# Learned-scorer blocks moved into the query stage, query weights loaded by halves, and attention products issued one step late

## Chip, cores and metric

The kernel runs on all 8 cores of one Trainium2 chip, with no exchange between them: core c computes batch row c mod 4, and of its 16 token tiles of 128 the even or the odd ones. The time is the device time of the slowest core in microseconds.

## What is computed

```python
xn = layernorm(x)                                  # x: 4 x 2048 x 4096
q = xn @ wq;  k = xn @ wk;  v = xn @ wv            # 32 query heads, one key/value head, causal
att = softmax(q k^T / sqrt(128)) v @ wo
# feed-forward side branch on xn
query = xn @ Wq.T; rq = query @ Wr.T; rk = aux_keys @ Wr.T
w = softmax(...) over the 8 best of 1024 slots     # router
aux = (w @ aux_values) @ Wvd.T @ Wvu.T
learned = gelu(xn @ Wu1.T + bu1) @ Wu2.T + bu2     # 1024 hidden units: the "learned scorer"
norm_var = log1p(var(xn)) / mean over ALL tokens of log1p(var(xn))
u = clip(0.5 * norm_var + 2.5 * sigmoid(learned), 0, 5)
gate = sigmoid(w1 * clip((u - .5) / 1.5, 0, 1) + bias), zeroed under .05
out = x + att + xn + gate * aux
```

## The kernel before

Every core owns 1024 query tokens. The matrices are cut into 32 chunks of 128 along the 4096 axis; a "block" is 64 matmuls of 128x512 (32 chunks, two token halves `th`) accumulated into two PSUM banks. Code is written in program order; each engine runs its own instructions strictly in that order, and semaphores carry what it waits for: `sc.tok("sp")` is all that TensorE has signalled so far, `"sv"` VectorE, `"sa"` ScalarE, `"d_..."` one DMA counter each. `bar()` makes every engine wait for the others.

- **`p_a`** (from L537) streams the core's own batch row and makes the K and V tiles and token statistics. **`p_own`** (L787) loads the own tokens into `big_a`, subtracts the mean, and does the router. Its last part (from `p_lr`) is the learned scorer: 8 blocks `uc`, each a 1 MB weight load `wub` (one buffer, L1061, on GpSimd's queue), 64 matmuls into `p_l`, a chain on VectorE and ScalarE that makes GELU (L1084 to L1124: eleven operations on VectorE, with an exponential between), and two matmuls into `p_lr` (L1133) that wait for that chain. TensorE has nothing else to do while the chain runs.
- **`p_b`** (L1158) is the query projection: 32 blocks. Weights are 1 MB a block in two buffers `wqb`, results in four PSUM banks `p_qp`, scaled into `q_bf` by VectorE (L1198). The load of block b+2 waits on GpSimd's queue for block b's matmuls:

```python
            def _g(gq, blk=blk, p=p):
                if blk >= 2:
                    sc.wait(gq, "POOL", wq_cons[blk - 2])
                sc.inc(gq.dma_start(out=wqb[p].ap(), in_=self.dt["wq_t"].ap()[blk]),
                       "d_wq%d" % p, 16)
```

- **feeds** (`feed_init`, `feed_step`, L147 to L255): the mean of log1p(var) needs all four batch rows, so 48 foreign tiles are "fed" between other work: 32 matmuls of the tile with itself into `p_st`, a diagonal sum on VectorE (L198, L201), 32 matmuls with a column of ones, a few single-column operations, then the 1 MB load of the tile after the next (L166), which waits for the second set of matmuls. `p_b` has a feed after every second block (16), `p_c` after each half head until all are done (32, so in the first 16 heads). A feed's first matmul waits for everything that VectorE has been given so far.
- **`p_c`** (L1217) is attention. For each head h: a prologue that bounds the scores (square of q L1313, two matmuls with ones L1321 each copied to SBUF L1329, a maximum L1335, a square root by two small ScalarE operations, a broadcast L1363, L1370); then for each half `qh` (8 chunk products for the first, 16 for the second): scores into the two buffers `p_pr` (L1395, mask L1400), exponentials of two chunks at a time into `PT_bf` (ScalarE, L1417), and, when the last exponential of the half is there, the products with V into `p_av` (L1434) and with ones into `p_sum` (L1439). VectorE then divides (reciprocal L1449, 3.36 us; product L1454), and a feed may follow.
- **`p_d`** (L1469) is the output projection, 32 blocks. The change does not touch it.

## Time and profile before

| | us |
|---|---|
| median of the two timed runs (3744.67 and 3902.75) | 3823.71 |
| profiled execution, own time | 3784.68 |
| its span, slowest core (core 3) | 3783.1 |
| spans of the eight cores | 3727.4 to 3783.1 |
| mean granted TensorE clock, cores 0 to 3 / 4 to 7 | 0.743 / 0.754 |

The stages of core 3 by the profile: K/V and statistics until about 395, own tokens and router until 814, learned scorer until 1098, query projection until 1711, attention until 3140, gate and first broadcasts until 3211, output projection until 3783. TensorE is busy 62% of the span, VectorE 26%, ScalarE 10%, GpSimd 9%. "Granted clock" is the share of 2.4 GHz that the chip let TensorE have; 0.5 is its lower level, 1.2 GHz. A duration of one matmul contains its latency, so the rate is read from 64 matmuls together.

### The profile page before, as it was taken

To read this page: it belongs to the slowest core of one execution; us is meant where nothing else is said; L and a number is where in the kernel's file an instruction comes from. 1 tells how busy PE (TensorE), PEld (TensorE's weight loads), DVE (VectorE), ACT (ScalarE), POOL (GpSimd) and SP (SyncE) were. 2 spreads that over 40 slices of the span, in tenths; PEclk is the share of its full clock that TensorE was granted. 3 is DMA by queue.
4 is the path that set the end of the run, shared out by engine and by line. 5 is a ranking of instruction groups with operands and counts; after the bars stand their busy time and mean duration, and the time that the engine had idled before them with its cause. 6 is when DMAs were issued, how large, how long until landed. Compare 5 with 4: busy or idle time off the path is not lost.

```text
span 3783.1 us, 33463 instructions; the slowest of 8 cores (3727.4 to 3783.1 us)
## 1 busy us (share of the span) xinstructions
PE 2345.6 (62%) x13650; PEld 1194.3 (32%) x13650; DVE 976.1 (26%) x1623; ACT 394.9 (10%) x661; POOL 336.0 (9%) x309
## 2 busy tenths in 40 slices
PE   3554335445439988995565555555556554888887
PEld 2444112112114444442333333333222221333333
DVE  2333140334431011112223222223333334111111
ACT  0000000000000000001221222122323320000000
POOL 0000012000000000000000000000000000344443
PEclk8666555557768899985666666666777775999998
DMA  4222525011134454541222212120000002354554
GB/s 69 45 52 38 86 42 80 1 22 24 32 56 75 83 89 87 101 78 28 40 38 37 42 34 45 34 45 0 1 1 0 1 0 56 89 126 119 124 121 100
DMA packets 40333, 202.73 MB, mean 54 GB/s; under 512 B 5301, under 2 KB 9526, under 8 KB 22134
## 3 DMA queue, kind: packets, MB, share of 16 engines
q0 software_dynamic: 29984, 166.35, 25.3%
q1 hardware_dynamic: 10198, 34.23, 2.3%
q8 instruction: 111, 1.82, 0.2%
q14 instruction: 40, 0.33, 0.0%
HBM read 350.12 MB, written 16.78 MB: 97 GB/s over the span
## 4 chain that ended last, share of the span: by engine, by line
PE 48%; DVE 22%; DMA 10%; ACT 8%; issue 7%; POOL 3%; another core or an unknown queue 1%; DVEq 1%; ACTq 0%; SPq 0%; POOLq 0%
PE p_qp L384 10%; PE p_wo L384 7%; ACT PT_bf L1417 6%; PE p_st L384 5%; PE p_av L1434 5%; DVE rsb L1449 4%; PE p_sum L1439 4%; DMA wqb<-wq_t 4%; DMA wob<-wo_t 4%; PE p_l L384 3%; PE p_pr L1395 2%; DVE xkv L715 2%; DMA wvdb<-wvdT 2%; PE p_k L384 1%; DVE t_f L1116 1%
## 5 line engine op out<-in xcount | busy, mean ns | idle before, releaser
L384 PE MATMUL p_qp<-big_a,wqb 128*128 128x512 bf16 x2048 | 493.9, 407 | 32.1 <-DMA wqb<-wq_t 32.1
L384 PE MATMUL p_wo<-big_a,wob 128*128 128x512 bf16 x2048 | 458.9, 386 | 66.4 <-DMA wob<-wo_t 47.2
L1449 DVE RECIPROCAL rsb<-p_sum 128x512 f32<-128x512 f32 x64 | 214.9, 3358 | 674.6 <-PE p_sum L1439 674.6
L1417 ACT ACTIVATE PT_bf<-p_pr,negmg_col 128x1024 bf16<-128x1024 f32 (+3 forms) x384 | 323.3, 897 | 195.3 <-PE p_pr L1400 112.9
L1395 PE MATMUL p_pr<-q_bf,K_bf 128*128 128x512 bf16 (+3 forms) x768 | 266.7, 424 | 122.3 <-ACT PT_bf L1417 108.7
L384 PEld LDWEIGHTS p_qp<-big_a,wqb 128*128 128x128 bf16 x2048 | 209.5, 103 | 308.7 <-issue 169.2
L384 PEld LDWEIGHTS p_wo<-big_a,wob 128*128 128x128 bf16 x2048 | 201.0, 99 | 325.3 <-issue 98.0
L384 PE MATMUL p_st<-f_xkv 128*128 128x128 bf16 x1536 | 144.7, 280 | 165.7 <-DVE big_a L1454 141.0
L1434 PE MATMUL p_av<-PT_bf,V_bf 128*128 128x512 bf16 (+3 forms) x768 | 188.1, 411 | 48.1 <-ACT PT_bf L1417 48.1
L384 PEld LDWEIGHTS p_st<-f_xkv 128*128 128x128 bf16 x1536 | 135.2, 130 | 178.4 <-issue 178.4
L1395 PEld LDWEIGHTS p_pr<-q_bf,K_bf 128*128 128x128 bf16 x768 | 80.2, 113 | 283.8 <-issue 272.8
L1198 DVE TENSOR_TENSOR q_bf<-p_qp,u_own_b 128x512 bf16<-128x512 f32 x64 | 41.2, 686 | 467.9 <-PE p_qp L384 467.9
L1439 PE MATMUL p_sum<-PT_bf,ones_mat_b 128*128 128x512 bf16 (+3 forms) x768 | 155.3, 358 | 0.0
L166 POOL DMA_DIRECT2D f_xkv<-x_all_t x48 | 25.4, 529 | 1238.7 <-PE p_st L384 1001.1
L1321 PE MATMUL p_nm<-q_bf,ones_mat_b 128*128 128x512 bf16 x64 | 37.4, 585 | 156.5 <-DVE q_bf L1313 126.7
L384 PE MATMUL p_l<-big_a,wub 128*128 128x512 bf16 x512 | 128.3, 418 | 9.2 <-DMA wub<-wu1T_t 9.2
L1400 PE MATMUL p_pr<-masks_sb,eye_b 128*128 128x128 bf16 x512 | 133.5, 276 | 0.0
L1434 PEld LDWEIGHTS p_av<-PT_bf,V_bf 128*128 128x128 bf16 x768 | 84.8, 116 | 152.3 <-issue 118.6
L230 ACT ACTIVATE f_cols<-f_cols 128x1 f32<-128x1 f32 x48 | 9.7, 203 | 1110.8 <-DVE f_cols L223 1110.8
L384 PE MATMUL p_k<-xkv,wkv_sb 128*128 128x128 bf16 x512 | 56.0, 307 | 81.2 <-DVE xkv L715 81.2
L1577 POOL TENSOR_TENSOR outst<-xfb,u_b 128x1024 f32<-128x1024 f32 x32 | 74.8, 2336 | 353.4 <-DVE auxg L1567 353.4
L1593 DVE TENSOR_TENSOR outst<-outst,p_wo 128x512 f32<-128x512 f32 x64 | 41.1, 684 | 246.4 <-POOL outst L1583 246.4
(205 smaller groups left out, 1951.3 us busy)
## 6 DMA issues: line engine op xcount, KB each, us to landing
f_xkv<-x_all_t POOLq DMA_DIRECT2D x48, 1024.0 KB, 8.0
wqb<-wq_t POOLq DMA_DIRECT2D x32, 1024.0 KB, 11.9
wob<-wo_t POOLq DMA_DIRECT2D x32, 1024.0 KB, 9.6
xkv<-x_all_t POOLq DMA_DIRECT2D x16, 1024.0 KB, 9.2
xfb<-xmT SPq DMA_DIRECT2D x32, 512.0 KB, 9.5
outT<-outst SPq DMA_DIRECT2D x32, 512.0 KB, 8.7
big_a<-xm_t POOLq DMA_DIRECT2D x1, 8192.0 KB, 58.3
avb<-avT POOLq DMA_DIRECT2D x32, 256.0 KB, 3.6
```

Source lines behind the costliest of these rows:

```text
L384: m = t.matmul(out_ap, l, r, start=(i == 0), stop=(i == n - 1))
L715: sc.inc(v.tensor_tensor(xkv[p][:, :, :], xkv[p][:, :, :], m_sl, ALU.subtract), "sv", 1)
L1116: sc.inc(v.reciprocal(t1_f[:, :], t2_f[:, :]), "sv", 1)
L1198: sc.inc(v.tensor_tensor(self.q_bf[:, blk, 512 * th:512 * (th + 1)], p_qp[2 * p + th][:, :], self.u_own_b[:, 512 * th:512 * (th + 1)], ALU ...
L1395: m = t.matmul(psl, self.K_bf[:, 128 * c:128 * (c + 1)], self.q_bf[:, h, qo:qo + wdt], start=True, stop=(not has_mask))
L1400: m = t.matmul(p_pair[par][:, 512 * ci:512 * ci + 128], self.eye_b[:, :], self.masks_sb[:, js, c % 2, :], start=False, stop=True)
L1417: sc.inc(a.activation(dst, src, AF.Exp, scale=S_ATT, bias=negmg_col[:, :]), "sa", 1)
L1434: t.matmul(p_av[:, qo - base:512], self.V_bf[:, c, :], PT_bf[:, off[c]:off[c] + wdt], start=(i == 0), stop=(i == n - 1))
L1439: m = t.matmul(p_sum[:, qo - base:512], self.ones_mat_b[:, :], PT_bf[:, off[c]:off[c] + wdt], start=(i == 0), stop=(i == n - 1))
L1449: sc.inc(v.reciprocal(rsb[:, :], p_sum[:, :]), "sv", 1)
L1577: sc.inc(g.tensor_tensor(outst[p][:, :], xfb[p][:, :], self.u1_b[:, :], ALU.mult), "sg", 1)
L1593: sc.inc(v.tensor_tensor(outst[p][:, sl], outst[p][:, sl], p_wo[2 * p + th][:, :], ALU.add), "sv", 1)
```

## The change

1. `p_own` ends with the router. The learned scorer is now `wu1_init`, `wu1_step` and `wu1_finish`: `p_b` loads the first `wub`, does one step after every fourth query block and copies the result at its end. One barrier goes. The GELU chain is shorter: it uses gelu = z * 1/(1+exp(-2y)) directly, so two of the VectorE operations after the reciprocal go, and z*z, the polynomial and their product are written in bf16 instead of f32.
2. Query weights come in halves of 16 chunks (512 KB) into two half-size buffers, and there are two PSUM banks instead of four. The loop is chunk outermost, token half inside. Half buffers of block b+1 wait for the end of block b.
3. Attention keeps one half head pending: the scores and exponentials of a half are issued before the products (`emit_av`) of the half before. `PT_bf` becomes two buffers. The scores' buffers are now waited for across halves.
4. In the prologue the two copies become maxima of 512 straight from PSUM, and the maximum over 1024 becomes one of two numbers.
5. The constant `sel32_f`, which nothing read, and its load go.

```diff
     def p_b(self):
-        wqb = [self.sbx("wqb0", (128, 32, 128), BF16),
-               self.sbx("wqb1", (128, 32, 128), BF16)]
-        p_qp = [self.psx("p_qp%d" % i, [128, 512]) for i in range(4)]
+        wqb = [self.sbx("wqb0", (128, 16, 128), BF16),
+               self.sbx("wqb1", (128, 16, 128), BF16)]
+        p_qp = [self.psx("p_qp%d" % i, [128, 512]) for i in range(2)]
+        wq_cons = [None] * 64
+        self.wu1_init()
+        def load(hb):
+            blk, hf = divmod(hb, 2)
+            p = hb % 2
+            def _g(gq, hb=hb, blk=blk, hf=hf, p=p):
+                if hb >= 2:
+                    sc.wait(gq, "POOL", wq_cons[hb - 2])
+                sc.inc(gq.dma_start(
+                    out=wqb[p].ap(),
+                    in_=self.dt["wq_t"].ap()[blk][:, 16 * hf:16 * (hf + 1), :]),
+                    "d_wq%d" % p, 16)
...
         for blk in range(32):
+            def _t(t, blk=blk):
+                sc.wait(t, "PE", self.xm_tok)
+                if blk >= 1:
+                    sc.wait(t, "PE", wq_evac[blk - 1])
+                for hf in range(2):
+                    pb = (2 * blk + hf) % 2
+                    sc.wait(t, "PE", ("d_wq%d" % pb, 16 * (blk + 1)))
+                    for ci in range(16):
+                        c = 16 * hf + ci
+                        for th in range(2):
+                            m = t.matmul(
+                                p_qp[th][:, :], wqb[pb][:, ci, :],
+                                big[:, c, 512 * th:512 * (th + 1)],
+                                start=(c == 0), stop=(c == 31))
+                sc.inc(m, "sp", 1)
+                wq_cons[2 * blk] = sc.tok("sp")
+                wq_cons[2 * blk + 1] = sc.tok("sp")
...
             if blk % 2 == 0:
                 self.feed_step()
-            if blk + 2 < 32:
-                load(blk + 2)
+            if blk % 4 == 3:
+                self.wu1_step()
+            for hb in (2 * blk + 2, 2 * blk + 3):
+                if hb < 64:
+                    load(hb)
+        while self.wu1_done < 8:
+            self.wu1_step()
+        self.wu1_finish()
```

The GELU chain inside `wu1_step` (`rf` is f32, `tb` and `z_bf` are bf16), and the attention loop:

```diff
+            sc.inc(v.tensor_tensor(tb[:, :], z_bf[:, :], z_bf[:, :], ALU.mult),
+            sc.inc(v.tensor_scalar(tb[:, :], tb[:, :], 2.0 * GELU_C2,
+                                   2.0 * GELU_C1, ALU.mult, ALU.add), "sv", 1)
+            sc.inc(v.tensor_tensor(tb[:, :], z_bf[:, :], tb[:, :], ALU.mult),
+            sc.inc(a.activation(rf[:, :], tb[:, :], AF.Exp, scale=-1.0), "sa", 1)
+            sc.inc(v.tensor_scalar(rf[:, :], rf[:, :], 1.0, None, ALU.add), "sv", 1)
+            sc.inc(v.reciprocal(rf[:, :], rf[:, :]), "sv", 1)
+            sc.inc(v.tensor_tensor(g_bf[:, :], z_bf[:, :], rf[:, :], ALU.mult),
...
-                        sc.inc(v.tensor_copy(nm_f[0:1, 512 * th2:512 * (th2 + 1)],
-                                             p_nm[0:1, :]), "sv", 1)
+                        sc.inc(v.reduce_max(kcol[0:1, th2:th2 + 1], p_nm[0:1, :],
+                                            axis=AX.X), "sv", 1)
...
-                    sc.inc(v.reduce_max(kcol[0:1, 1:2], nm_f[0:1, :], axis=AX.X),
-                           "sv", 1)
+                    sc.inc(v.tensor_tensor(kcol[0:1, 1:2], kcol[0:1, 0:1],
+                                           kcol[0:1, 1:2], ALU.max), "sv", 1)
...
+                    st = (h, qh, chs, off, sc.tok("sa"), PTb)
+                    if pend is not None:
+                        av_evac = emit_av(pend)
+                    pend = st
+            av_evac = emit_av(pend)
```

GpSimd's queue in the query stage, over one pair of blocks and into the next. `wqb` is the query weights, `f_xkv` a feed's tile, `wub` the learned scorer's weights, `[waits sp]` a wait for TensorE, and the branches only lead from one piece of code to the next. Before:

```order
L166 DMA f_xkv<-x_all_t 128x4096 [waits sp]
L77 UNCONDITIONAL_BRANCH
L1173 DMA wqb<-wq_t 128x4096
L77 UNCONDITIONAL_BRANCH
L1173 DMA wqb<-wq_t 128x4096 [waits sp]
L77 UNCONDITIONAL_BRANCH
L166 DMA f_xkv<-x_all_t 128x4096 [waits sp]
L77 UNCONDITIONAL_BRANCH
L1173 DMA wqb<-wq_t 128x4096
```

The same queue after, from the loads behind a plain block (the second of four) to the first load behind the learned-scorer step:

```order
L1176 DMA wqb<-wq_t 128x2048 [waits sp]
L77 UNCONDITIONAL_BRANCH
L1176 DMA wqb<-wq_t 128x2048
L77 UNCONDITIONAL_BRANCH
L166 DMA f_xkv<-x_all_t 128x4096 [waits sp]
L77 UNCONDITIONAL_BRANCH
L1176 DMA wqb<-wq_t 128x2048
L77 UNCONDITIONAL_BRANCH
L1176 DMA wqb<-wq_t 128x2048
L77 UNCONDITIONAL_BRANCH
L1069 DMA wub<-wu1T_t 128x4096 [waits sp]
```

What moved: a block's weights are asked for by two loads, both behind the end of the block before; behind a feed they come after the feed's own tile. After the learned-scorer step the next two `wqb` loads follow `wub`.

TensorE in the query stage, before, from the end of a feed over two blocks:

```order
L384 MATMUL p_st<-ones_col_b,f_xkv 128x1 [waits sv]
L384 MATMUL p_st<-ones_col_b,f_xkv 128x1 x31
L68 UNCONDITIONAL_BRANCH
L384 MATMUL p_qp<-big_a,wqb 128x512 [waits d_wq1]
L384 MATMUL p_qp<-big_a,wqb 128x512 x63
L68 UNCONDITIONAL_BRANCH
L384 MATMUL p_qp<-big_a,wqb 128x512 [waits d_wq0]
L384 MATMUL p_qp<-big_a,wqb 128x512 x63
```

TensorE after, around the first learned-scorer step:

```order
L1195 MATMUL p_qp<-big_a,wqb 128x512 [waits d_wq0]
L1195 MATMUL p_qp<-big_a,wqb 128x512 x31
L1195 MATMUL p_qp<-big_a,wqb 128x512 [waits d_wq1]
L1195 MATMUL p_qp<-big_a,wqb 128x512 x31
L68 UNCONDITIONAL_BRANCH
L384 MATMUL p_l<-big_a,wub 128x512 [waits d_wu0,sv]
L384 MATMUL p_l<-big_a,wub 128x512 x63
L68 UNCONDITIONAL_BRANCH
L1140 MATMUL p_lr<-g_bf,wu2c_b 1x512 [waits sv]
L1140 MATMUL p_lr<-g_bf,wu2c_b 1x512
L68 UNCONDITIONAL_BRANCH
L1195 MATMUL p_qp<-big_a,wqb 128x512 [waits d_wq0]
```

What moved: a block has a wait at its middle (for the second buffer), and after every fourth block stand a block on `p_l` and the two matmuls on `p_lr` that wait for the GELU chain, ahead of the next query block.

TensorE in attention, before, where the first half of a head goes over from scores (`p_pr`) to products (`p_av`, `p_sum`):

```order
L1395 MATMUL p_pr<-q_bf,K_bf 128x128
L1400 MATMUL p_pr<-masks_sb,eye_b 128x128
L68 UNCONDITIONAL_BRANCH
L1434 MATMUL p_av<-PT_bf,V_bf 128x512 [waits sa]
L1434 MATMUL p_av<-PT_bf,V_bf 128x512
L1434 MATMUL p_av<-PT_bf,V_bf 128x384 x2
L1434 MATMUL p_av<-PT_bf,V_bf 128x256 x2
L1434 MATMUL p_av<-PT_bf,V_bf 128x128 x2
L1439 MATMUL p_sum<-PT_bf,ones_mat_b 128x512 x2
```

The same place after, from the second head on:

```order
L1448 MATMUL p_pr<-q_bf,K_bf 128x128
L1453 MATMUL p_pr<-masks_sb,eye_b 128x128
L68 UNCONDITIONAL_BRANCH
L1336 MATMUL p_av<-PT_bf,V_bf 128x512 x10
L1336 MATMUL p_av<-PT_bf,V_bf 128x384 x2
L1336 MATMUL p_av<-PT_bf,V_bf 128x256 x2
L1336 MATMUL p_av<-PT_bf,V_bf 128x128 x2
L1341 MATMUL p_sum<-PT_bf,ones_mat_b 128x512 x10
L1341 MATMUL p_sum<-PT_bf,ones_mat_b 128x384 x2
```

What moved: behind the first half's scores now stand the 16 products of the previous head's second half, and there is no wait for ScalarE at the first of them. The products of the first half follow behind the second half's scores in the same way.

## Rows read from the trace of the kernel before

**Rows 1.** The page: span of the slowest core, and its granted TensorE clock by slice.

```profile
span 3783.1 us, 33463 instructions; the slowest of 8 cores (3727.4 to 3783.1 us)
...
PEclk8666555557768899985666666666777775999998
```

**Rows 2.** Busy time by stretch, in us from the start, of the slowest core.

```profile
core 3: us, PE busy (x) PEld busy (x) DVE busy (x) ACT busy (x) POOL busy (x), PEclk, DMA share, GB/s
...
814.00:1098.00 284.00, 135.95 (x528) 54.36 (x528) 120.57 (x90) 8.45 (x8) 4.23 (x8) 0.73 0.17 30
1098.00:1711.00 613.00, 539.73 (x3072) 253.00 (x3072) 65.75 (x195) 9.74 (x48) 26.44 (x50) 0.89 0.47 86
1711.00:2595.00 884.00, 500.33 (x3524) 284.69 (x3524) 240.80 (x442) 187.40 (x322) 15.86 (x30) 0.64 0.20 37
2595.00:3140.00 545.00, 310.80 (x1472) 144.51 (x1472) 188.06 (x177) 167.16 (x225) 0.00 (x0) 0.75 0.00 0
```

**Rows 3.** Timeline of TensorE and GpSimd: query block, feed, next block, loads.

```profile
1354.55 13.97 PE L384 MATMUL p_qp<-big_a,wqb 128*128 128x512 bf16 x64 [1.42 <-DMA wqb<-wq_t]
1370.07 1.95 PE L384 MATMUL p_st<-f_xkv 128*128 128x128 bf16 x32 [1.54 <-DVE q_bf L1198]
1373.75 1.46 PE L384 MATMUL p_qp<-big_a,wqb 128*128 128x512 bf16 x6
...
1374.43 0.53 POOL L166 DMA_DIRECT2D f_xkv<-x_all_t  x1 [20.23 <-PE p_st L384]
```

**Rows 4.** DMA issues: KB each, median us from issue to landing.

```profile
f_xkv<-x_all_t POOLq DMA_DIRECT2D x48, 1024.0 KB, 8.0
wub<-wu1T_t POOLq DMA_DIRECT2D x8, 1024.0 KB, 7.9
avb<-avT POOLq DMA_DIRECT2D x32, 256.0 KB, 3.6
```

**Rows 5.** Chain of waits, loads of wqb: start us, us, what.

```profile
1100.89 21.87 DMA wqb<-wq_t
...
1446.71 13.05 DMA wqb<-wq_t
```

**Rows 6.** Timeline of two output blocks on TensorE, with the idle time before.

```profile
3250.43 16.37 PE L384 MATMUL p_wo<-big_a,wob 128*128 128x512 bf16 x64 [4.43 <-DMA wob<-wo_t]
...
3510.84 15.66 PE L384 MATMUL p_wo<-big_a,wob 128*128 128x512 bf16 x64 [3.82 <-DMA wob<-wo_t]
```

**Rows 7.** Timeline of one learned-scorer block and parts of its chain.

```profile
1063.66 15.80 PE L384 MATMUL p_l<-big_a,wub 128*128 128x512 bf16 x64
...
1081.82 1.23 DVE L1093 TENSOR_TENSOR t_f<-z_bf 128x1024 f32<-128x1024 bf16 x1
...
1093.89 0.69 DVE L1118 TENSOR_SCALAR t_f<-t_f 128x1024 f32<-128x1024 f32 x1
...
1096.86 1.01 PE L1133 MATMUL p_lr<-g_bf,wu2c_b 128*1 128x512 bf16 x2 [17.39 <-DVE g_bf L1124]
```

**Rows 8.** Groups of instructions, by line.

```profile
L1434 PE MATMUL p_av<-PT_bf,V_bf 128*128 128x512 bf16 (+3 forms) x768 | 188.1, 411 | 48.1 <-ACT PT_bf L1417 48.1
L1329 DVE COPY nm_f<-p_nm 1x512 f32<-1x512 f32 x64 | 43.4, 679 | 53.6 <-PE p_nm L1321 53.6
L1335 DVE TENSOR_REDUCE kcol<-nm_f 1x1 f32<-1x1024 f32 x32 | 38.6, 1207 | 3.7 <-DVE nm_f L1329 0.5
L1313 DVE TENSOR_TENSOR q_bf<-q_bf 128x1024 bf16<-128x1024 bf16 x32 | 21.9, 684 | 0.0
```

**Rows 9.** Busy time in a stretch of the query stage, columns as in rows 2.

```profile
1182.00:1340.00 158.00, 148.08 (x804) 67.67 (x801) 16.45 (x52) 2.44 (x12) 6.50 (x13) 0.82 0.43 80
```

**Rows 10.** Timeline of TensorE in one head without feeds.

```profile
2936.25 0.58 PE L1321 MATMUL p_nm<-q_bf,ones_mat_b 128*128 128x512 bf16 x1 [5.00 <-DVE q_bf L1313]
...
2947.72 2.29 PE L1434 MATMUL p_av<-PT_bf,V_bf 128*128 128x512 bf16 x8 [0.71 <-ACT PT_bf L1417]
2949.81 2.10 PE L1439 MATMUL p_sum<-PT_bf,ones_mat_b 128*128 128x512 bf16 x8
```

More of the change, by code:

```diff
@@ L447, in build @@
         self.selown_f = sb("selown_f", (16, 8), F32)
-        self.sel32_f = sb("sel32_f", (32, 32), F32)
         self.cb = sb("cb", (128, 2), F32)
@@ L1139, in p_own @@
-        learned_tok = sc.tok("sp")
-        def _vlr(v):
-            sc.wait(v, "DVE", learned_tok)
-            for th in range(2):
-                sc.inc(v.tensor_copy(self.learned_row[0:1, 512 * th:512 * (th + 1)],
-                                     self.p_lr[th][:, :]), "sv", 1)
-        self.dve(_vlr)
         if self.debug:
@@ L1156, in p_own, with wu1_init, wuload, _g @@
             self.pool(_sdbg)
+    def wu1_init(self):
+        sc = self
+        self.p_lr = [self.psx("p_lr0", [1, 512]), self.psx("p_lr1", [1, 512])]
+        self.wu_wub = self.sbx("wub", (128, 32, 128), BF16)
+        self.wu_rf = self.sbx("rf_f", (128, NTOK), F32)
+        self.wu_tb = self.sbx("tb_bf", (128, NTOK), BF16)
+        self.wu_z = self.sbx("z_bf", (128, NTOK), BF16)
+        self.wu_g = self.sbx("g_bf", (128, NTOK), BF16)
+        self.wu_pl = [self.psx("p_l0", [128, 512]), self.psx("p_l1", [128, 512])]
+        self.wu_cons = [None] * 8
+        self.wu1_done = 0
+        def wuload(uc):
+            def _g(gq, uc=uc):
+                if uc >= 1:
+                    sc.wait(gq, "POOL", self.wu_cons[uc - 1])
+                sc.inc(gq.dma_start(out=self.wu_wub.ap(),
+                                    in_=self.dt["wu1T_t"].ap()[uc]), "d_wu0", 16)
+            self.pool(_g)
+        self._wuload = wuload
+        wuload(0)
@@ L1158, in p_b, with wu1_finish, _vlr @@
+    def wu1_finish(self):
+        sc = self
+        learned_tok = sc.tok("sp")
+        def _vlr(v):
+            sc.wait(v, "DVE", learned_tok)
+            for th in range(2):
+                sc.inc(v.tensor_copy(self.learned_row[0:1, 512 * th:512 * (th + 1)],
+                                     self.p_lr[th][:, :]), "sv", 1)
+        self.dve(_vlr)
+        self.learned_tok = sc.tok("sv")
     def p_b(self):
@@ L1199, in _v @@
                         self.q_bf[:, blk, 512 * th:512 * (th + 1)],
-                        p_qp[2 * p + th][:, :],
+                        p_qp[th][:, :],
                         self.u_own_b[:, 512 * th:512 * (th + 1)], ALU.mult), "sv", 1)
@@ L1309, in p_c, with emit_av, _t2, _v6 @@
             av_evac = None
+            pend = None
+            pair_evac = [None, None]
+            PT2 = [PT_bf, self.sbx("PT_bf2", (128, 6656), BF16)]
+            def emit_av(st):
+                h, qh, chs, off, exp_done, PTb = st
+                base = 512 * qh
+                def _t2(t, av_war=av_evac):
+                    sc.wait(t, "PE", exp_done, av_war)
+                    n = len(chs)
+                    for (i, (c, qo, wdt)) in enumerate(chs):
+                        t.matmul(p_av[:, qo - base:512], self.V_bf[:, c, :],
+                                 PTb[:, off[c]:off[c] + wdt],
+                                 start=(i == 0), stop=(i == n - 1))
+                    m = None
+                    for (i, (c, qo, wdt)) in enumerate(chs):
+                        m = t.matmul(p_sum[:, qo - base:512],
+                                     self.ones_mat_b[:, :],
+                                     PTb[:, off[c]:off[c] + wdt],
+                                     start=(i == 0), stop=(i == n - 1))
+                    sc.inc(m, "sp", 1)
+                self.pe(_t2)
+                av_tok = sc.tok("sp")
+                def _v6(v, av_tok=av_tok):
+                    sc.wait(v, "DVE", av_tok)
+                    sc.inc(v.reciprocal(rsb[:, :], p_sum[:, :]), "sv", 1)
+                self.dve(_v6)
+                def _v7(v, h=h, qh=qh):
+                    sc.wait(v, "DVE", sc.tok("sv"))
+                    sc.inc(v.tensor_tensor(big[:, h, 512 * qh:512 * (qh + 1)],
+                                           p_av[:, :], rsb[:, :], ALU.mult),
+                           "sv", 1)
+                self.dve(_v7)
+                self.feed_step()
+                return sc.tok("sv")
             for h in range(H):
@@ L1407, in p_c, with _a1 @@
                         st_tok = sc.tok("sp")
-                        def _a1(a, pair=pair, par=par, st_tok=st_tok, off=off):
+                        def _a1(a, pair=pair, par=par, st_tok=st_tok, off=off,
+                                PTb=PTb):
                             sc.wait(a, "ACT", st_tok)
```

220 lines of the change are left out of this document (68 added, 152 removed).

## The prediction

> **What bounds the kernel now.** I read the page first, then busy time by stretch, then the chain of waits and the timeline inside the stages that the change touches. The slowest core spans 3783.1 us [rows 1]. The stages touched are the learned scorer (284 us), the query projection (613 us) and attention (884 and 545 us with and without feeds) [rows 2]. The reader is to see there that no engine is full except TensorE in the query projection: 540 of 613 us at 0.89 of full clock. In the scorer TensorE works 136 of 284 us and then waits for VectorE's chain; in attention it works about 57% of the time at 0.64 to 0.75, so short waits in series set the pace. So the question for the query stage is what becomes of its near full TensorE, and for the other two which links of a serial chain go.
>
> The sum goes against the profiled execution, 3784.7 us (span 3783.1 and 1.6 around it). That is 1.0% under the median of the two runs shown and 1.1% over the faster one. About 2% either way is what a measurement can tell from no change.
>
> **Query stage, what hides the loads today.** Two 1 MB buffers: while a block runs, the next block's weights are there or under way, and TensorE's idle time before a block is about 1.4 us [rows 3]. After the change each half buffer waits for the end of the whole block before, since both entries of `wq_cons` are the signal that is given at the block's end. No weight load runs beside a query block any more. What is left to hide it is only what stands between two blocks. A cycle is four blocks, eight cycles in all:
>
> - Loading times. 1 MB alone lands 7.9 us after its issue, 256 KB 3.6 us [rows 4]; a straight line gives 5.0 us for 512 KB. Loads on this queue are served one after the other: a `wqb` of 1 MB issued 0.5 us behind a feed's tile lands after 13.05 us, so 2 MB take 13.6 us from the first issue, where the feed's tile alone takes 8.0 [rows 4, 5]. Half a block behind a tile is then 8.0 + 2.8 = 10.8 us. The Trainium skill (DMA: Bandwidth & Descriptors, Anatomy of one DMA, SWDGE path) gives about 2 us plus size over 436 GB/s, which would be 3.2 us for 512 KB and would take some 14 us off my total; but it gives 4.4 us for 1 MB where this trace has 7.9, so I stay with the rows.
> - From the end of the work waited for to the issue are 0.5 us (the feed's matmuls end near 1373.9, the load starts at 1374.43 [rows 3]); from landing to the first matmul I allow 0.1 to 0.2. So: after a feed TensorE waits 0.5 + 10.8 + 0.1 = 11.4 us, twice a cycle (after blocks 1 and 3): 22.8. After block 2 nothing stands between: 0.5 + 5.0 + 0.2 = 5.7 us. After block 4 comes the scorer step; there `wub` and the half block are issued when its matmuls end, land 11.4 us later and lie under the chain of 15.5 us below: nothing. The second half lands 2.9 us after the first, under 32 matmuls of 7 us.
> - Blocks. Back to back a block takes 14.0 us [rows 3]. After TensorE sat idle for long it takes 15.8 [rows 7], after 3.8 us 15.7 and after 4.4 us 16.4 [rows 6]: the granted clock has dropped to the lower level, 1.2 GHz, and the first matmuls run at that. All four blocks now come after such an idle time: 3 x 15.8 + 15.7 = 63.1 us.
> - Feeds: from 1368.5 to 1373.75, 5.2 us each [rows 3], two: 10.4.
> - Scorer step: it waits 1.5 us for VectorE's scaling (as the feed does, 1.54 in [rows 3]), then runs at full rate, 14.0: 15.5 us. The chain behind it takes 17.4 us of waiting and 1.0 of `p_lr` now [rows 7], 18.4. Two operations of 0.69 + 0.1 go (1.6). Two products drop from 1.23 to the 0.68 of an all-bf16 product [rows 7, 8] (1.1). The bf16 polynomial is shown by no row; between 0 and half of 0.69, I take 0.2. That leaves 15.5 us.
>
> A cycle is 63.1 + 22.8 + 5.7 + 10.4 + 15.5 + 15.5 = 133.0 us, eight are 1064. The start: before, the first `wqb` landed 24.8 us into the stage, behind two tiles (1100.89 + 21.87 - 1098 [rows 5]); now `wub` comes too and half a `wqb` less: + 2.8, 27.6. The final copy adds 1.3. The stage is 1093 us, against 284 + 613 = 897 for the two stages that it replaces [rows 2]: **+196 us**. (The barrier itself goes with the first copy's wait; under 1 us.)
>
> Behind the waiting loads on GpSimd's queue stand only more loads; VectorE's scaling of a block is done 1.3 us after it, far inside the gap, so two PSUM banks instead of four cost nothing while the gaps are there; without them it would be 1.5 us a block.
>
> **Attention.** The products no longer wait for the last exponential: 48.1 us over 64 halves [rows 8]. The gap is closed by the other half's products, which are ready. The prologue: two copies of 0.68 become two maxima over the same 512 numbers; no row has one, but half of the 1.21 of a maximum over 1024 is 0.60, and the copy is 0.68, so nothing changes there. The maximum over 1024 (1.21 us, 32 times, on the path, since TensorE waits for the bound) becomes one of two numbers, about 0.2: -33 us [rows 8]. The prologue itself stays open: it still stands behind the products of the first half, their reciprocal and the square (5.0 us idle [rows 10]). Feeds wait for VectorE as before. **-81 us**. Bounds: 0 if the clock eats it; -81 and the rival below.
>
> Double buffering of the exponentials, the scores' waits across halves and the `sel32_f` load: nothing, each lies under work that is longer.
>
> **Sum.** 3784.7 + 196 - 81 = 3900 us, 3.0% slower.
>
> Ends: if a feed's tile did not delay a half load (gap 8.6) and 512 KB took 3.6 (gap 4.3), a cycle is 7.0 us shorter, -56. If no block lost clock, -57. If a half load took as long as a whole one (14.2 and 8.6), +68; blocks of 16.4, +20; no gain in attention, +81. I take the middle values since each has the nearer row.
>
> **Rivals.**
> 1. *The loads are cheap, the rest as summed*: 3900 - 56 = 3844, 1.6% slower, within what can be told. For it: halves may overlap with the tile on the 16 DMA engines. Against: 13.05 against 8.0 us for second and first in line.
> 2. *Attention wins clock back* (not slower). Today the products of the first half run at the low level: 2.29 + 2.10 us less overlap [rows 10], for 2 x 2560 columns that need 2.1 at 2.4 GHz. If scores followed at once by 32 dense products raise the clock early and it holds through the rest of the head, 2.2 us go in each of 32 heads, and about 2 more in the 16 with feeds: -102, giving 3798, or with rival 1's loads 3742. It decides if the first half's products take 2.1 us after the change. Against it: the scores that come first are still at the low level, and the loss may just move to the larger products. The point from which the kernel is not slower is 115 us beyond my sum.
> 3. *The whole stage at a reduced clock.* From 1182 to 1340 the granted clock was 0.82 though TensorE was busy nearly throughout [rows 9]; a 14.0 us block is then 17.1. If 40 dense blocks (32 and 8 scorer ones) ran so, + 125: 4025. Against: the gaps make it less dense, and the stage as a whole had 0.89. The Trainium skill (TensorE: Matmul & The Clock Gate, Part 1) has a limiter for three or more cores of a die running dense matmuls, 13/16 of the clock, 0.81. By that rule the time would be this rival's; the row of 0.82 agrees, the rest of the stage does not.
> 4. *The change does not do what it says*: if the loads by halves did stream behind the work (a release in mid-block), the stage would lose its gaps (228 us): 3672. The order of the code excludes it; 1 in 50.
>
> **How the numbers follow.** Forecast 0.65, rival 1 0.15, rival 2 0.08, rival 3 0.08, rival 4 0.02, others 0.02. Slower by over 2% (over 3860): nearly all of the forecast and rival 3, and a little of the others, 0.76. Within 2%: rival 1, most of rival 2 and the forecast's low end, 0.20. Faster: 0.04. Range: 3815 (rival 1 with some clock) to 3985 (the high ends of the loads and half of rival 3).
>
> **What would show it.** `wqb` idle time before `p_qp` near 8 x 28.5 + 28 = 256 us where it was 32; blocks of 15.7 to 15.8; chain before `p_lr` near 14.5 instead of 17.4; `p_av` idle near 0; the stage to attention near 1093 us long and attention near 1348. Wrong if the gaps after feeds are under 9 us, if blocks run in 14.0 after them, or if attention is shorter than 1280 us.

## The result, and the profile after

The changed kernel takes 3874.7 us (median of 9 runs), the kernel before 3752.3 us (8 runs). The ratio is 1.034, 95% interval 1.032 to 1.035: slower. The forecast was 3900 us in a range of 3815 to 3985. The profiled execution after took 3867.6 us.

In some executions of every kernel one die has a lower TensorE clock and its cores take longer: medians here are of all executions, ratios leave out those that were slowed markedly, and in the profiled execution of the kernel before the slower die, that of core 3, was at 0.743 where the other was at 0.754. That made the stretch from the scorer's start to attention 32 us longer than the same code takes in the run with the maxima alone (below). Busy time in that stretch, columns as in [rows 2], of the kernel before and of that run:

```profile
814.00:1722.90 908.90, 677.87 (x3604) 307.70 (x3605) 193.67 (x295) 18.59 (x58) 30.67 (x58) 0.83 0.37 68
```
```profile
816.00:1693.00 877.00, 635.09 (x3605) 295.86 (x3605) 193.59 (x295) 18.59 (x58) 30.67 (x58) 0.89 0.38 71
```

The page of the profile after, span and clock, in 40 slices:

```profile
span 3866.0 us, 33409 instructions; the slowest of 8 cores (3850.2 to 3866.0 us)
PEclk7667555568788888878766676666777776899999
```

Busy time by stretch of the changed kernel; the columns are those of [rows 2]. The first stretch is the query stage with the scorer in it, the second attention:

```profile
812.00:1920.00 1108.00, 669.70 (x3543) 307.10 (x3600) 163.68 (x266) 18.23 (x56) 49.16 (x90) 0.80 0.30 55
1920.00:3239.00 1319.00, 759.48 (x4938) 421.49 (x4997) 395.86 (x620) 354.87 (x546) 15.86 (x30) 0.71 0.14 25
```

The two stages of 284 and 613 us in [rows 2] have become one of 1108 us: + 211 (forecast + 196). Attention went from 1429 to 1319: - 110 (forecast - 81). The clock moved in both: the query stage with the scorer in it runs at 0.80, where the two stages together had 0.83, or 0.89 in the undisturbed run (the two rows above); attention runs at 0.71, where its two stretches had 0.64 and 0.75 [rows 2]. In the page's row of the clock (40 slices of 96.6 us) the query stage with the scorer reaches from the middle of slice 9 to slice 20.

The groups of the changed kernel, by what TensorE waits for (busy us, mean ns, idle time before and its releaser):

```profile
L1195 PE MATMUL p_qp<-big_a,wqb 128*128 128x512 bf16 x1999 | 504.6, 416 | 269.8 <-DMA wqb<-wq_t 268.1
L384 PE MATMUL p_l<-big_a,wub 128*128 128x512 bf16 x504 | 111.4, 379 | 12.8 <-DVE q_bf L1208 12.3
L1140 PE MATMUL p_lr<-g_bf,wu2c_b 128*1 128x512 bf16 x16 | 8.1, 609 | 116.5 <-DVE g_bf L1131 116.5
L1336 PE MATMUL p_av<-PT_bf,V_bf 128*128 128x512 bf16 (+3 forms) x758 | 172.9, 388 | 5.8 <-DVE big_a L1356 4.4
```

`p_qp` waits 268 us for its weights (forecast 256); `p_av` waits 5.8 where [rows 8] have 48.1; `p_lr` waits 14.6 on the mean (forecast 14.5, [rows 7] 17.39). Some matmul records are missing from this trace (1999 of 2048 for `p_qp`), so its busy times are a little low. The first block of the stage, and then a cycle of four blocks, on TensorE's timeline (start, duration, and in brackets the idle time before):

```profile
839.69 15.14 PE L1195 MATMUL p_qp<-big_a,wqb 128*128 128x512 bf16 x62 [28.96 <-DMA wqb<-wq_t]
...
1112.42 1.01 PE L1140 MATMUL p_lr<-g_bf,wu2c_b 128*1 128x512 bf16 x2 [14.47 <-DVE g_bf L1131]
1113.36 15.04 PE L1195 MATMUL p_qp<-big_a,wqb 128*128 128x512 bf16 x63
1129.95 1.95 PE L384 MATMUL p_st<-f_xkv 128*128 128x128 bf16 x32 [1.54 <-DVE q_bf L1208]
...
1145.13 16.00 PE L1195 MATMUL p_qp<-big_a,wqb 128*128 128x512 bf16 x62 [11.37 <-DMA wqb<-wq_t]
1167.10 15.46 PE L1195 MATMUL p_qp<-big_a,wqb 128*128 128x512 bf16 x63 [5.96 <-DMA wqb<-wq_t]
...
1200.56 15.60 PE L1195 MATMUL p_qp<-big_a,wqb 128*128 128x512 bf16 x62 [12.64 <-DMA wqb<-wq_t]
1217.71 13.97 PE L384 MATMUL p_l<-big_a,wub 128*128 128x512 bf16 x63 [1.54 <-DVE q_bf L1208]
```

Read it from the brackets: after each feed a gap of 11.4 to 12.6 us, after the block with no feed behind it 6.0, and every query block takes 15.0 to 16.0 us (14.9 to 16.9 over all eight cycles) where [rows 3] have 13.97. Only the scorer block, which waits 1.5 us for VectorE and for no load, runs in 13.97. The granted clock (the third number from the end of each row) shows what the longer blocks lose. The first row is the start of the block at 1145.13, behind its gap, the second the scorer block at 1217.71:

```profile
1145.20:1147.00 1.80, 1.80 (x5) 0.67 (x5) 0.00 (x0) 0.00 (x0) 0.00 (x0) 0.50 0.65 130
```
```profile
1217.80:1231.00 13.20, 13.15 (x61) 5.97 (x62) 0.00 (x0) 0.00 (x0) 0.00 (x0) 1.00 0.00 1
```

Eight cycles with three such gaps, 29.97 us in this one, and the wait before the first block (28.96 us) are 269 us of waiting, where the group has 268.

### The profile page after: what moved, and what is told of

It reads as the page before. It is cut to its first block, busy times and chain, and to the rows that moved or that the text cites. A ratio compares the mean times of both kernels' runs of the same rounds, so it can differ in the third digit from the quotient of the medians.

```text
span 3866.0 us, 33409 instructions; the slowest of 8 cores (3850.2 to 3866.0 us)
## 1 busy us (share of the span) xinstructions
PE 2275.6 (59%) x13490; PEld 1179.9 (31%) x13650; DVE 920.2 (24%) x1607; ACT 395.3 (10%) x661; POOL 354.6 (9%) x341
## 4 chain that ended last, share of the span: by engine, by line
PE 50%; DVE 20%; DMA 12%; issue 7%; ACT 6%; POOL 3%; another core or an unknown queue 1%; DVEq 1%; ACTq 0%; POOLq 0%; SPq 0%
PE p_qp L1195 13%; PE p_wo L384 7%; DMA wqb<-wq_t 6%; PE p_st L384 5%; ACT PT_bf L1469 4%; DVE rsb L1351 4%; PE p_av L1336 4%; PE p_sum L1341 3%; PE p_pr L1448 3%; DMA wob<-wo_t 3%; PE p_l L384 3%; DVE xkv L712 2%; DMA wvdb<-wvdT 2%; PE p_k L384 1%
## 5 line engine op out<-in xcount | busy, mean ns | idle before, releaser
L1195 PE MATMUL p_qp<-big_a,wqb 128*128 128x512 bf16 x1999 | 504.6, 416 | 269.8 <-DMA wqb<-wq_t 268.1
L1336 PE MATMUL p_av<-PT_bf,V_bf 128*128 128x512 bf16 (+3 forms) x758 | 172.9, 388 | 5.8 <-DVE big_a L1356 4.4
L1341 PE MATMUL p_sum<-PT_bf,ones_mat_b 128*128 128x512 bf16 (+2 forms) x762 | 136.5, 329 | 0.5 <-issue 0.2
L1374 PE MATMUL p_nm<-q_bf,ones_mat_b 128*128 128x512 bf16 x43 | 25.1, 584 | 169.2 <-DVE kcol L1382 115.8
L384 PE MATMUL p_l<-big_a,wub 128*128 128x512 bf16 x504 | 111.4, 379 | 12.8 <-DVE q_bf L1208 12.3
```

The lines of the kernel that those rows point to most:

```text
L384: m = t.matmul(out_ap, l, r, start=(i == 0), stop=(i == n - 1))
L1195: m = t.matmul(p_qp[th][:, :], wqb[pb][:, ci, :], big[:, c, 512 * th:512 * (th + 1)], start=(c == 0), stop=(c == 31))
L1336: t.matmul(p_av[:, qo - base:512], self.V_bf[:, c, :], PTb[:, off[c]:off[c] + wdt], start=(i == 0), stop=(i == n - 1))
L1341: m = t.matmul(p_sum[:, qo - base:512], self.ones_mat_b[:, :], PTb[:, off[c]:off[c] + wdt], start=(i == 0), stop=(i == n - 1))
```

## The experiments

Ratios are to the kernel before, with 95% intervals; a difference between two kernels is the difference of their ratios times 3752 us. "p_qp idle" is the idle time of TensorE in front of the query products.

### Which of the two orders holds the loads back

The change ties both half buffers to the end of the block, and it also issues the loads behind the feed's and the scorer's. Three runs undo the one, the other, and both. All three start from the changed kernel.

**mid_release**: a half buffer is free when its own 32 products are done.

```
-                sc.inc(m, "sp", 1)
-                wq_cons[2 * blk] = sc.tok("sp")
-                wq_cons[2 * blk + 1] = sc.tok("sp")
+                    sc.inc(m, "sp", 1)
+                    wq_cons[2 * blk + hf] = sc.tok("sp")
```

> The changed kernel, but TensorE also signals at the middle of a query block, and the first half buffer of the next block waits for that instead of the block's end; the order on GpSimd's queue is unchanged. Theory (a load waits for the end of its block, and behind a feed also for the feed and its tile): only the gap after block 2 of four goes, 6.0 us to about 0.5, with the 1.5 us of low clock behind it, so 8 x 7 = 56 us less, near 3820; the gaps after a feed stay at 11.4 to 12.6 us. Rival (the release alone is the cause everywhere): all gaps shrink, 8 x 28 = 225 us less, near 3650. Rival (the loss is lower clock, not loads): no change, 3875.

Measured: 3823.1 us, ratio 1.021 (1.019 to 1.023); 48 us less than the change.

**loads_ahead**: the two half loads are issued before the feed's and the scorer's.

```
+            for hb in (2 * blk + 2, 2 * blk + 3):
+                if hb < 64:
+                    load(hb)
             if blk % 2 == 0:
                 self.feed_step()
             if blk % 4 == 3:
                 self.wu1_step()
-            for hb in (2 * blk + 2, 2 * blk + 3):
-                if hb < 64:
-                    load(hb)
```

> The changed kernel, but the two half loads of the next block are issued ahead of the feed and of the learned-scorer step in GpSimd's queue; they still wait for the block's end. Theory: after a feed the gap falls from 11.4 to about 0.5 us, since the load (5.5 us from the block's end) lies under the feed's 5.2 us; the gap after block 2 stays at 6.0. 16 x 11 = 176 us of waiting and some 25 us of low clock less: near 3675. Rival (the release alone): no change, 3875. Rival (the loads are limited by DMA rate, not order): the feed's tile then delays something else, gaps stay over 8 us, 3820 or more.

Measured: 3715.9 us, ratio 0.985 (0.982 to 0.987). Against the change 184 us less.

**mid_and_ahead**: both edits.

> The changed kernel with both: release at mid-block for the first half, and loads ahead of the feed and the scorer step. Theory: no gap is left except VectorE's scaling of the one pair of PSUM banks (1.5 us after block 2, 8 times): 228 us of waiting and up to 50 us of low clock less, near 3620. If denser TensorE work is met by a reduced granted clock (0.8 and a block of 17 us, as in part of the stage of the kernel before), up to 100 us of it comes back: 3720.

Measured: 3606.8 us, ratio 0.963 (0.961 to 0.966). The query products in the three runs, in this order:

```profile
L1195 PE MATMUL p_qp<-big_a,wqb 128*128 128x512 bf16 x2048 | 494.9, 407 | 231.4 <-DMA wqb<-wq_t 218.0 <-DVE q_bf L1207 13.4
```
```profile
L1195 PE MATMUL p_qp<-big_a,wqb 128*128 128x512 bf16 x2048 | 495.3, 407 | 96.6 <-DMA wqb<-wq_t 96.6
```
```profile
L1195 PE MATMUL p_qp<-big_a,wqb 128*128 128x512 bf16 x2048 | 461.5, 387 | 41.5 <-DMA wqb<-wq_t 28.2 <-DVE q_bf L1207 13.3
```

The wait for the loads goes 268, 218, 97, 28 us, and the last 28 are the first load of the stage. A release in mid-block alone is worth little, since the load still stands on GpSimd's queue behind a feed, whose tile waits for work behind the whole block. Both together are worth 263 us: 240 us leave the wait for loads, 13 of them come back as a new one, and the products themselves get faster, their mean falling from 416 to 387 ns. The new wait, 8 x 1.65 us, is for VectorE's scaling: the two PSUM banks in place of four, which cost nothing while a gap covered them. It comes once in four blocks, where no feed and no scorer step stands between; the prediction had put it at 1.5 us a block. Of the expectations for the three runs (3820, 3675 and 3620 us), the first and the third came out (3823 and 3607), and the second's 200 us less was 184. The rival that loads are limited by the rate of the DMAs and not by their order falls with the second run: only the order was changed there.

### Halves alone, without the scorer

**before_halves**: the kernel before with the changed `p_b` without its `wu1_` calls.

```
-        wqb = [self.sbx("wqb0", (128, 32, 128), BF16),
-               self.sbx("wqb1", (128, 32, 128), BF16)]
+        wqb = [self.sbx("wqb0", (128, 16, 128), BF16),
+               self.sbx("wqb1", (128, 16, 128), BF16)]
...
+                sc.inc(m, "sp", 1)
+                wq_cons[2 * blk] = sc.tok("sp")
+                wq_cons[2 * blk + 1] = sc.tok("sp")
```

> The kernel before with one part of the change alone: query weights loaded by halves into two half buffers that both wait for the end of the block before, and two PSUM banks instead of four. The scorer keeps its own stage and attention its old order. My theory (the halves, not the moved scorer, cost the time): 16 times a gap of 11.4 us behind a feed and one of 5.7 us behind the other block, 274 us, and blocks of 15.7 instead of 14.0, 54 us, less the idle time of 32 us there now: + 290 us, about 4040 us, a ratio of 1.077; p_qp idle over 250 us. It is dearer than the change itself by some 60 us, since in the change the scorer step covers every fourth gap. Rival (moving the scorer into the query stage costs it, as more feeds and loads share the stage): within 1% of the kernel before, about 3780 us.

Measured: 4055.3 us, ratio 1.079 (1.066 to 1.092). Its query products, and below them those of the kernel before in the run with the maxima alone (whose query stage is the kernel before's):

```profile
L1193 PE MATMUL p_qp<-big_a,wqb 128*128 128x512 bf16 x2048 | 515.5, 419 | 295.3 <-DMA wqb<-wq_t 295.3
```
```profile
L384 PE MATMUL p_qp<-big_a,wqb 128*128 128x512 bf16 x2048 | 454.5, 383 | 40.4 <-DMA wqb<-wq_t 40.2
```

255 us more waiting and 61 us more in the products themselves, together 316 us, which is what this stage is longer by (from the first `wub` load to the first `p_nm` product 1191.4 us, 876.2 in the run with the maxima alone). So the halves are the cause by themselves, and moving the scorer is not: put between the blocks, its step even hides every fourth gap, and the same stretch of the changed kernel is only 1119.8 us. This run also has the new loop order and the two PSUM banks. They are not what costs: mid_and_ahead keeps both and has 28 us of waiting for loads and 461.5 us of products. What costs is that no half is asked for before the whole block has ended, and behind a feed only after the feed's tile. The same order on the queue cost little in the kernel before, where a load had a block of lead (1.4 us idle [rows 3]).

### The parts of the attention change

**before_attention**: the kernel before with the whole changed `p_c`.

> The kernel before with the attention part of the change alone (pending half, two exponential buffers, maxima from PSUM). From the trace of after the attention stage is 111 us shorter; theory: the same here, 3750 - 111 = 3640, ratio 0.970. Rival (attention was faster only because of what the new query stage left behind): less than 80 us.

Measured: 3630.5 us, ratio 0.972 (0.966 to 0.979). Attention takes 1299 us here (1299 to 1303 on the eight cores), 1306 in the changed kernel and 1417 in the kernel before (the measure is given below), so its gain does not come from what the new query stage leaves behind.

**before_maxima**: of it, only the maxima.

```
-                        sc.inc(v.tensor_copy(nm_f[0:1, 512 * th2:512 * (th2 + 1)],
-                                             p_nm[0:1, :]), "sv", 1)
+                        sc.inc(v.reduce_max(kcol[0:1, th2:th2 + 1], p_nm[0:1, :],
+                                            axis=AX.X), "sv", 1)
...
-                    sc.inc(v.reduce_max(kcol[0:1, 1:2], nm_f[0:1, :], axis=AX.X),
-                           "sv", 1)
+                    sc.inc(v.tensor_tensor(kcol[0:1, 1:2], kcol[0:1, 0:1],
+                                           kcol[0:1, 1:2], ALU.max), "sv", 1)
```

> The kernel before with one part of the attention change alone: two maxima over 512 numbers straight from PSUM and one maximum of two numbers, in place of two copies and a maximum over 1024. My theory: the maximum over 1024 was on the path, 32 x (1.21 - 0.15) = 33 us less, about 3718 us, a ratio of 0.991. The whole attention change measured 122 us, so some 89 us are then the delayed products' (48 of waiting and the clock). Rival (the prologue lies under the products of the half before, so that the maximum costs nothing): 3750 us, ratio 1.000. If it gives over 50 us, the prologue's shortness wins clock back.

Measured: 3726.1 us, ratio 0.993 (0.988 to 0.998), 27 us less by the ratio.

**delayed_products**: the kernel before with the changed `p_c`, but the edit above undone (and `nm_f` in bf16).

> The kernel before with the other part of the attention change alone: the products of a half wait behind the scores of the next half, while the maxima stay as two copies and one maximum over 1024 (the row of copies is bf16 here, for room). Theory A (the two parts of the attention change add up, and the wait of 33 us that the maxima take away comes back in full when they stay): 3630.5 + 33 = 3664 us, a ratio of 0.976. Theory B (the shorter prologue gives back clock as it did in the run with the maxima alone, where TensorE's products in attention took 23 us more for 34 us less waiting): 3630.5 + 12 = 3643 us, a ratio of 0.971, and TensorE's busy time in the attention stage is below the 768 us of the run with both parts by some 20 us. Both expect p_av idle under 6 us and the wait for kcol near 109 us.

Measured: 3647.6 us, ratio 0.974 (0.972 to 0.976). The total alone does not tell A (0.976) from B (0.971); the stage does: 20 of the 33 us come back, where A had 33 and B 12, and TensorE is busy 15 us less than in the run with both parts, where B had some 20. So it lies between the two, with B right that clock is given back. The same measure for all four kernels is from the start of the first `p_nm` product to the end of the last write of `big_a` in attention. For the kernel before and for the run with both parts it comes from these lines (first and last start of each, durations in ns ahead of them):

```profile
L1321 PE MATMUL p_nm<-q_bf,ones_mat_b x64: 582/586/586, 1722.9 to 3108.4; 128*128 128x512 bf16 x64
L1454 DVE TENSOR_TENSOR big_a<-p_av,rsb x64: 692/692/692, 1742.5 to 3139.6; 128x512 bf16<-128x512 f32 x64
```
```profile
L1358 PE MATMUL p_nm<-q_bf,ones_mat_b x64: 582/585/586, 1691.5 to 2949.2; 128*128 128x512 bf16 x64
L1340 DVE TENSOR_TENSOR big_a<-p_av,rsb x64: 690/692/692, 1716.2 to 2990.0; 128x512 bf16<-128x512 f32 x64
```

The waits, and TensorE's busy time in the stretch by a core that has all or all but one of its 4992 matmul records (the slowest core, but core 7 for the delayed products alone and core 3 in all others):

| attention | length us | wait for kcol | p_av idle | TensorE busy |
|---|---|---|---|---|
| kernel before | 1417.4 | 109.3 | 48.1 | 809 |
| maxima alone | 1402.6 | 75.5 | 49.0 | 832 |
| delayed products alone | 1319.2 | 109.6 | 5.8 | 753 |
| both | 1299.2 | 75.9 | 4.4 | 768 |

The lengths differ little from core to core (1411 to 1421, 1399 to 1403, 1315 to 1319 and 1299 to 1303 us on the eight cores). The busy times are read from these rows, one for each kernel of the table:

```profile
1722.90:3140.30 1417.40, 808.95 (x4992) 428.86 (x4992) 421.80 (x607) 354.16 (x544) 15.86 (x30) 0.68 0.13 23
```
```profile
1693.00:3095.60 1402.60, 831.64 (x4992) 437.77 (x4992) 387.74 (x607) 354.32 (x544) 15.85 (x30) 0.67 0.13 23
```
```profile
1685.00:3004.20 1319.20, 752.50 (x4991) 412.38 (x4991) 423.84 (x611) 354.71 (x544) 15.86 (x30) 0.71 0.14 24
```
```profile
1691.50:2990.70 1299.20, 767.64 (x4992) 420.60 (x4992) 387.87 (x607) 353.96 (x544) 15.85 (x30) 0.72 0.14 25
```

The two parts add up: the delayed products give 98 us without the new maxima and 103 with them, the maxima 15 and 20. But neither gives what its wait says. The maxima take away 34 us of waiting in both orders and the stage gets only 15 to 20 shorter, as the same products take 15 to 23 us longer. The delayed products take away 42 to 45 us of waiting, and 56 to 64 us of the products' own time besides. The run with the maxima alone shows by group where its clock went:

```profile
L1395 PE MATMUL p_pr<-q_bf,K_bf 128*128 128x512 bf16 (+3 forms) x768 | 278.4, 442 | 117.8 <-ACT PT_bf L1417 104.2 <-DVE negmg_col L1370 13.6
L1439 PE MATMUL p_sum<-PT_bf,ones_mat_b 128*128 128x512 bf16 (+3 forms) x768 | 161.7, 368 | 0.0
```

In the kernel before these are 266.7 and 155.3 us, for the same instructions. By heads, the loss lies in the first half of the 16 heads with a feed. The table has the products with V and with ones of each half, added up over 16 heads, from the start of the first `p_av` product to the end of the last `p_sum` product, in us:

| products | first half, 16 heads with feeds | second half, the same | first half, 16 heads without | second half, the same | all |
|---|---|---|---|---|---|
| kernel before | 50 | 121 | 68 | 93 | 332 |
| maxima alone | 68 | 120 | 60 | 93 | 341 |
| both | 46 | 100 | 39 | 112 | 298 |

At full clock a first half takes 2.1 to 2.3 us and a second half 5.8; with a start at the low level they take up to 4.4 and 8. In the kernel before, eight of the 16 first halves with feeds took 2.3 us, with the maxima alone none (4.0 to 4.4). Why a shorter pause leaves TensorE at the low level for longer was not settled.

### The scorer's place, and a better version

**before_gelu_attention**: the kernel before with the changed attention and the shorter GELU chain; the scorer keeps its own stage and the query weights stay whole.

> The kernel before with the change's attention and with its shorter GELU chain, but the scorer stays in its own stage and the query weights stay whole, 1 MB each. My theory (moving the scorer wins nothing by itself, only the shorter chain does, 8 x 3 us): 24 us less than the 3630.5 of the change's attention alone, about 3606 us, a ratio of 0.963, the same as the kernel that has the moved scorer with early releases and early loads (3607). Rival (the scorer's place matters, its steps fill waits or keep the clock up in the query stage): it stays above that kernel by over 15 us, or it falls below by over 15 us if the halves still cost something there.

Measured: 3640.2 us median of 5 scattered runs, the lowest 3589.0; ratio 0.960 (0.949 to 0.972), the forecast 0.963 in the middle of it. The stages say it more sharply. From the first `wub` load to the first `p_nm` product it takes 1657.8 - 810.1 = 847.7 us, and in **mid_and_ahead** 1658.1 - 811.8 = 846.3; with the old chain it is 1693.0 - 816.8 = 876.2. So the shorter chain gives 28.5 us in 8 steps (3.6 each, 2.9 forecast; the wait for the chain itself falls from 139.1 to 115.7 us, 2.9 each), and the moved scorer and the halves together, once they are free of their gaps, give nothing. These are the slowest cores; over all eight the stretch is 829 to 848 us with the scorer in its own stage and 842 to 847 in mid_and_ahead. Two small things cancel: in mid_and_ahead the scorer blocks take 111.8 us in place of 123.7, and the query blocks 461.5 in place of 452.2, the ones behind the chain being slower. What halves and moved scorer cost or give apart from each other, free of gaps, no run shows.

**deferred_row**: what the moved scorer could be good for. From mid_and_ahead, the two `p_lr` products of a step are issued behind the next query block.

```
-        self.pe(_t2)
+        self.wu_late = _t2
+
+    def wu1_flush(self):
+        if self.wu_late is not None:
+            self.pe(self.wu_late)
+            self.wu_late = None
...
             self.pe(_t)
+            self.wu1_flush()
```

> The kernel with halves released in mid-block and loads issued ahead (3607 us), and besides: the two products of the scorer's row (p_lr) of a step are issued behind the next query block instead of at once, so that TensorE does not wait for the GELU chain. My theory: the chain of 14.5 us goes from the path in 7 of 8 steps, -101 us, and the blocks after it keep the higher clock, another -7 us: about 3500 us, a ratio of 0.934; p_lr idle under 16 us. Rival (the weight loads cannot keep up at 2 x 512 KB per 14 us beside feeds and wub, and the chain was hiding them): the p_qp idle time grows from 42 to over 100 us and the time stays above 3560 us.

Measured: ratio 0.925 (0.914 to 0.935); the median of 4 runs is 3537.1 us, the lowest 3473.8, the profiled one 3475.8.

```profile
L1202 PE MATMUL p_qp<-big_a,wqb 128*128 128x512 bf16 x2048 | 449.4, 380 | 40.4 <-DMA wqb<-wq_t 28.9 <-DVE q_bf L1215 11.6
L1141 PE MATMUL p_lr<-g_bf,wu2c_b 128*1 128x512 bf16 x16 | 5.2, 406 | 19.7 <-DVE g_bf L1132 19.7
```
```profile
1076.18 13.97 PE L384 MATMUL p_l<-big_a,wub 128*128 128x512 bf16 x64 [1.54 <-DVE q_bf L1215]
...
1089.99 13.98 PE L1202 MATMUL p_qp<-big_a,wqb 128*128 128x512 bf16 x64
```

The next query block follows the scorer block at once and takes 13.98 us; the chain of VectorE and ScalarE lies under it. `p_lr` waits 19.7 us in all, 0.65 to 1.0 a step and once the whole chain at the end (14.5), in place of 116.5. The loads keep up, so the rival of the expectation did not come. This version beats both kernels, by 7.5% and by 10.5%. The saving against mid_and_ahead up to the start of attention is (1658.1 - 811.8) - (1538.7 - 812.5) = 120 us, of which the products' own time is 12 (461.5 to 449.4).

## Why the prediction was right

The sign and the size held, and so did the mechanism in the query stage; in attention the waits were right and a second gain, the faster products, was put at nothing. Point by point:

- **The gaps.** Forecast 11.4 after a feed and 5.7 after the block without one. Measured are 5.9 to 6.2 for the latter and, from the second cycle on, 11.3 to 12.8 for the former; by the group it is (268.1 - 29.0) / 8 = 29.9 us a cycle, so 11.9 for a gap after a feed. Against 28.5 the term was 1.4 us a cycle too low, and 0.9 without the first cycle, whose first gap was 14.6. The first block began 27.7 us into the stage (839.7 - 812.0), forecast 27.6.
- **The loads.** The straight line through 256 KB and 1 MB [rows 4] gave 5.0 us for 512 KB, the fastest in the trace landed after 5.2. The rule of the Trainium skill (DMA: Bandwidth & Descriptors, Anatomy of one DMA, SWDGE path), 3.2 us as an estimate from its figures, does not agree: the gap after a free-standing issue would then be near 4 us, not 5.96. The median below is that of a half load, most of which stand behind a tile or another half:

```profile
wqb<-wq_t POOLq DMA_DIRECT2D x64, 512.0 KB, 10.0
```

- **Blocks at the low clock.** Forecast 63.1 for four; measured 62.1 in the cycle above and 62.1 to 64.7 in all eight, 63.3 on the mean. The single block moves between 14.9 and 16.9, which the sum doesn't show.
- **The scorer step.** 15.5 forecast, 1.54 + 13.97 measured; the chain 15.5 forecast, 14.47 + 1.01 measured. The bf16 polynomial was taken at 0.49 us and took 0.43.
- **The cycle.** 133.0 forecast; seven cycles between the first and last step's `p_lr` (976.5 and 1918.4 us) are 134.6 each. 8 x 1.6 = 13 of the stage's 15 us excess. Of the 1.6, 0.9 are the gaps, 0.3 the blocks and 0.3 the feeds, 5.4 us each where 5.2 was taken.
- **Attention.** This was the term that was mis-sized: - 81 forecast, - 110 measured. The waits were as summed (48.1 to 5.8, and 109.3 to 74.5 for the bound), and the clock was taken at nothing. Rival 2 had the mechanism and a test: the first half's products at 2.1 us. In 23 of the 32 heads they take 2.1 to 2.5 us now, against 2.29 + 2.10 in [rows 10]; in the head of these rows they take 2.13:

```profile
3065.86 1.03 PE L1336 MATMUL p_av<-PT_bf,V_bf 128*128 128x512 bf16 x7
3066.74 1.25 PE L1341 MATMUL p_sum<-PT_bf,ones_mat_b 128*128 128x512 bf16 x8
...
3082.24 4.36 PE L1336 MATMUL p_av<-PT_bf,V_bf 128*128 128x512 bf16 x16
3086.65 2.76 PE L1341 MATMUL p_sum<-PT_bf,ones_mat_b 128*128 128x512 bf16 x15
```

  But the larger products behind the next head's first scores now run in part at the low level, 4.36 + 2.76 us, where they took 2.97 + 2.98 behind the long half's scores in the old order (read from the run with the maxima alone). What I named against rival 2, that the loss may just move there, is seen in the heads without feeds, where the second halves' products went from 93 to 112 us; it did not eat the gain, since the first halves went from 68 to 39 there, and with feeds both halves gained, 50 to 46 and 121 to 100 (the table above). The net is 41 us less busy time between the kernel before and the run with both parts (809 to 768), so less than half of the rival's - 102. The rival priced all 32 first halves like the one of [rows 10], but in the kernel before eight of them took 2.3 us already.
- **The maxima.** Priced - 33, and - 15 to - 20 when made alone or last; the delayed products, priced - 48, gave - 98 to - 103. The forecast of the sum was nearer than that of its parts.
- **Rival 3.** It did not come, and the changed kernel was no test of it, as only its scorer blocks are dense; they take 13.97 us. deferred_row is the test: every block but the first takes 13.97 or 13.98, and on no core of it, of mid_and_ahead or of the run with the maxima alone does a block of the query stage behind the first take 17 us. The 0.82 of [rows 9] did not come again in the same code, whose clock was 0.89 on the mean instead of 0.83 (the two rows at the head of the result), and in the kernel before itself only cores 2 and 3 had it in that stretch. The other six had 0.99 or 1.00 there, as core 5 here. What set it off, no run shows.

```profile
1182.00:1340.00 158.00, 143.71 (x893) 69.82 (x894) 18.49 (x57) 3.04 (x15) 7.93 (x15) 1.00 0.54 99
```

- **What the forecast stood on.** Against the 877.0 us of the undisturbed run the changed stage is 1120.8 us (812.0 to 1932.8, the first `p_nm` product), + 244. That makes the sum 244 - 111 = + 133 us, where the medians differ by 122; the tail from attention to the end, which the change does not touch, is 627 us here and 637 in the run with the maxima alone. So + 196 was too small a price by some 32 us, because the 897 us that it was taken against were too long by them; the base of 3784.7 held the same 32 us, and they cancel. The forecast also came near through errors that cancel in part: against the profiled execution (3867.6) it is 32 us too high, of which attention is 29, the stages outside the change 18 (2 before them, 16 behind), less the 15 us that the query stage was priced too low. That they cancel in part is luck.

## What to carry to other kernels

A double buffer hides a load only if a part is released while there is still work on the other part: two half buffers released together are one buffer, whatever they are called. Look also at what stands in the queue ahead of the load; a release in mid-block was worth 48 us alone, and 263 with the loads moved ahead of a transfer that waits longer. When a chain on another engine is to be hidden, moving the step next to other work does nothing as long as its last instruction stands in front of that work on the waiting engine; issuing that instruction one block later gave 120 us.

## What the runs showed of the hardware

- Waiting time taken out of a stage at 0.64 to 0.75 of the clock is not worth its length: 34 us of waiting less gave 15 to 20 us (products 15 to 23 us slower), 42 to 45 us less in another place gave 98 to 103 (products 56 to 64 us faster). The second edit also makes the products of one half follow the scores of another without a break.
- A maximum over 512 numbers of one partition read from PSUM takes 0.68 us, as much as the copy of the same numbers that it replaces; the maximum over 1024 took 1.21 and that of two numbers 0.15:

```profile
L1329 DVE TENSOR_REDUCE kcol<-p_nm 1x1 f32<-1x512 f32 x64 | 43.4, 679 | 53.6 <-PE p_nm L1321 53.6
L1335 DVE TENSOR_TENSOR kcol<-kcol 1x1 f32<-1x1 f32 x32 | 4.7, 148 | 3.7 <-DVE kcol L1329 0.5
```

- A query block lost clock behind every gap of 5.9 us or more in these runs: 14.9 to 16.9 us in place of 13.97. Behind shorter ones it went both ways: 13.97 behind the 1.65 us of mid_and_ahead and deferred_row, but 15.66 behind 2.2 to 3.7 us on the slowest core of the run with the maxima alone, and 13.97 to 16.6 behind 0.5 to 2.2 us in loads_ahead. The length of the gap does not give the loss: the longest block of the changed kernel, 16.93 us, stood behind a gap of 6.23. For the run with halves alone this is one of many such:

```profile
1446.43 16.65 PE L1193 MATMUL p_qp<-big_a,wqb 128*128 128x512 bf16 x64 [6.10 <-DMA wqb<-wq_t]
```
